# Two edge-list scatters of a graph network: GpSimd waits for all transfers sent so far at every eighth

### What does this kernel compute?

```python
def _L0_gnn_ref(input, edge_index, edge_weight, weight, bias):
    support = input @ weight
    row, col = edge_index[0], edge_index[1]                 # 50,000 edges
    msgs = support[col] * edge_weight[:, None]
    return segment_sum(msgs, row, num_segments=3125) + bias

def _L1_gnn_ref(h, adj, direction, W_forward, W_reverse, attn_forward):
    src, dst = adj[0], adj[1]                               # the same 50,000 edges
    messages = (h @ W_forward.T)[src] * direction[:, 0:1] + (h @ W_reverse.T)[src] * direction[:, 1:2]
    ...                                                     # softmax of scores per head, by dst
    return segment_sum(messages * norm, dst)                # per head

x = x + _L0_gnn_ref(xn, ...) + _L0_mix_ref(xn, ...)
x = x + _L0_ffn_ref(_layernorm(x), ...)                     # shared and top-2 private experts
x = x + _L1_gnn_ref(xn, ...) + _L1_mix_ref(xn, ...)
x = x + _L1_ffn_ref(_layernorm(x), ...)                     # a second graph of 32,768 edges, experts
```

### What does the change do?

The part's turn number and the wait before a part's reuse go. In their place, before every eighth transfer (but not before the first), GpSimd waits for all four semaphores at the count of everything sent so far. The functions are those shown above; both lists use them.

```diff
+RUN = 8
+
+
 def scatter_records(c, block, ctx, e, begin=0, end=None):
...
         for j in range(begin, end):
-            h, turn = (j - begin) % FLIGHT // HALF, (j - begin) // FLIGHT
+            h = (j - begin) % FLIGHT // HALF
             if j in e.heads:
                 pool.wait_ge(e.ranked, 2 + e.heads.index(j))
                 pool.sem_inc(turns, 1)
-            if turn and (j - begin) % HALF == 0:
-                pool.wait_ge(moved[h], 16 * HALF * turn)
+            if j > begin and (j - begin) % RUN == 0:
+                for part in range(PARTS_IN_FLIGHT):
+                    sent = sum((i - begin) % FLIGHT // HALF == part for i in range(begin, j))
+                    if sent:
+                        pool.wait_ge(moved[part], 16 * sent)
                 pool.sem_inc(turns, 1)
             pool.indirect_dma_start(e.slots, bass.IndirectOffsetOnAxis(e.rows[:, j:j + 1], 0), e.rec[:, j, :], None)\
                 .then_inc(moved[h], 16)
```

### Where does the old version spend its time?

One profiled execution on the slowest core, in us unless ns is written; L12 is line 12 of the kernel. 1 busy time (PEld: TensorE's weight loads), 2 busy tenths in 40 slices (PEclk: granted clock), 3 DMA queues, 4 the chain that ended last, 5 costly groups with the idle time before them and its releaser, 6 DMA issues. The chain is left out here.

```text
span 2922.0 us, 34528 instructions
## 1 busy us (share of the span) xinstructions
PE 2166.5 (74%) x9997; PEld 1672.7 (57%) x9997; DVE 1675.7 (57%) x4663; ACT 1185.0 (41%) x3151; POOL 2036.5 (70%) x2064
## 2 busy tenths in 40 slices
PE   0275472277766778999999997688877766999993
PEld 0054361144344437878888876455555545788882
DVE  8937889366679875111000125788887766342337
ACT  0111353255555532222222213699954444344432
POOL 4777777677777766777777533777777774777761
PEclk9996555588888876999999999899987876999996
DMA  2020000533333341356666633322222241111111
GB/s 65 2 63 2 6 3 2 194 105 105 105 104 102 103 94 36 118 161 199 196 196 199 190 105 93 92 53 53 53 52 53 52 48 10 29 35 32 17 19 46
DMA packets 173390, 233.34 MB, mean 80 GB/s; under 512 B 59819, under 2 KB 136622, under 8 KB 172206
## 3 DMA queue, kind: packets, MB, share of 16 engines
q0 software_dynamic: 73664, 103.00, 15.8%
q1 hardware_dynamic: 96888, 118.21, 13.0%
q10 hardware_dynamic: 2678, 10.29, 0.9%
HBM read 192.31 MB, written 39.04 MB: 79 GB/s over the span
## 5 line engine op out<-in xcount | busy, mean ns | idle before, releaser
L831 POOL DMA_INDIRECT slots_gnn<-rec_gnn,slot_row_gnn x782 | 771.5, 987 | 285.9 <-issue 232.3
L2408 POOL DMA_INDIRECT arena<-table,rec_gnn x440 | 456.1, 1037 | 162.0 <-issue 125.9
L1222 POOL DMA_INDIRECT rows_gnn<-support,xT x416 | 401.6, 965 | 132.7 <-issue 112.4
L1266 PE MATMUL banks<-rows_gnn,one_hot 128*128 128x256 f32 x832 | 302.2, 477 | 205.7 <-DMA rows_gnn<-support,xT 181.6
L1266 PEld LDWEIGHTS banks<-rows_gnn,one_hot 128*128 128x128 f32 x832 | 158.0, 223 | 329.8 <-DMA rows_gnn<-support,xT 192.8
L2984 POOL DMA_INDIRECT source_rows<-table_g,source_router x256 | 245.7, 960 | 78.0 <-issue 64.0
L2507 PE MATMUL banks<-weighted,one_hot 128*128 128x260 f32 x880 | 265.3, 454 | 3.6 <-DVE weighted L2604 2.7
L1871 ACT ACTIVATE hidden_private<-banks,b_private 128x256 f32<-128x256 f32 x256 | 107.5, 471 | 354.9 <-PE banks L1829 354.9
L1829 PE MATMUL banks<-slot_xT,w_private 128*128 128x256 f32 x1024 | 228.7, 382 | 1.7 <-DVE slot_xT L1885 1.7
L1841 PE MATMUL banks<-w_private,hidden_private 128*128 128x256 f32 x1024 | 226.1, 379 | 0.0
L2507 PEld LDWEIGHTS banks<-weighted,one_hot 128*128 128x128 f32 x880 | 186.4, 222 | 60.8 <-issue 26.1
(11 more groups left out here) (559 smaller groups left out, 3981.1 us busy)
## 6 DMA issues: line engine op xcount, KB each, us to landing
w_private<-in_w1p SPq DMA_DIRECT2D x32, 1024.0 KB
w_private<-in_w2p SPq DMA_DIRECT2D x32, 1024.0 KB, 7.6
slots_gnn<-rec_gnn,slot_row_gnn POOLq DMA_INDIRECT x782, 2.1
slot_x<-zero_rows ACTq DMA_DIRECT2D x8, 1024.0 KB, 11.2
slot_rows<-slot_x SPq DMA_DIRECT2D x32, 256.0 KB, 7.5
slot_y<-slot_out SPq DMA_DIRECT2D x32, 256.0 KB, 2.2
arena<-table,rec_gnn POOLq DMA_INDIRECT x440
rows_gnn<-support,xT POOLq DMA_INDIRECT x416, 2.8
```

Source lines behind the costliest of these rows:

```text
L831: pool.indirect_dma_start(e.slots, bass.IndirectOffsetOnAxis(e.rows[:, j:j + 1], 0), e.rec[:, j, :], None)\
L1222: pool.indirect_dma_start(e.rows_in[:, k, :], None, table, bass.IndirectOffsetOnAxis(row, 0))\
L1266: mm = pe.matmul(bank_of(k // per), hot[:, k, :], e.rows_in[:, row, :], start=k % per == 0, stop=k % per == per - 1)
L2408: pool.indirect_dma_start(c.raw[:, t % RAW_RING, :], None, c.table1, bass.IndirectOffsetOnAxis(row, 0))\
```

### How fast was the old version?

| | |
|---|---|
| time, median of 3 runs (lowest to highest) | 2917.07 us (2916.69 to 2919.62) |
| profiled execution: its time, its span | 2923.78 us, 2922.0 us |
| PE (TensorE) busy | 2166.5 us (74%) |
| DVE (VectorE) busy | 1675.7 us (57%) |
| ACT (ScalarE) busy | 1185.0 us (41%) |
| POOL (GpSimd) busy | 2036.5 us (70%), 2064 instructions |
| record scatters (L831), 782 transfers | 771.5 us busy, mean 987 ns; 285.9 us idle before them |
| mean granted TensorE clock | 0.854 of full speed |

### Faster or slower?

The edit cost 6.9% of the run time.

| | before | after |
|---|---|---|
| time, median of 8 runs each | 2918.63 us (2916.06 to 2925.09) | 3120.08 us (3116.3 to 3131.76) |
| ratio after to before, 95% interval | | 1.0694 (1.0679 to 1.071) |
| profiled execution, span | 2922.0 us | 3122.6 us |
| GpSimd busy | 2036.5 us | 2038.7 us |
| idle before the record scatters | 285.9 us | 546.4 us |

The account below looks back on a forecast made before the run. GpSimd's issue of record transfers, one every 1.26 us, was taken as the bound. 2917 us plus 77 us (first list) plus 9 us (second list, after idle time and fetch waits) gave 3003 us, range 2968 to 3035 us.

Parts of the forecast that it names:

- The first scatter lies on the path: End of the first scatter: no other engine is close behind, so every microsecond added there is added to the span.
- A stop there costs 1.6 us, so 48 make 77 us: First list: 2.9 us from start to start in place of 1.26, at 48 stops, 77 us all on the path.
- the 2.1 us of landing: Each stop: the newest record transfer was taken to land 2.1 us after its issue.
- the 0.84 us until GpSimd starts again: Each stop: GpSimd's next instruction starts 0.84 us after the landing, as seen once after the node rows.
- A stop costs the same 1.6 us in the second list, 67 us for 42: Second list, its other 343 transfers: 42 stops at the first list's price add 67 us.
- The room of 53 us: Before the fetches of expert outputs at 1717.53 us: 53.33 us of GpSimd idle time absorbs second-list loss.
- a loss of 72 us to leave 19 us: Second list's end: moves from 1664 to about 1736 us, so the scatter ends 19 us too late for the fetches.
- the 10 us that were forecast: Fetches of expert outputs: they waited some 10 us for VectorE, which takes up part of the 19 us.
- 77 + 9 = 86 us: Whole kernel: 77 us from the first list plus about 9 us left of the second, on top of 2917 us.
- mostly hidden: Second list's first 48 transfers: 5 stops cost 8 us, most of it hidden behind the experts' start.
- The top of the range, near 3035 us: Whole kernel: the time if a stop costs 1.9 us.
- The way out that was named: Record scatters: a drained queue issues and lands its eight faster, leaving 2917 us; chance of faster 0.01, within 0.2% 0.02.

### Why was the prediction right in its direction and wrong in its size?

Predicted were 3003 us (2968 to 3035 us), measured 3120 us. The main cause of the 201 us: at every eighth transfer GpSimd now waits for the landing (the completion in memory) of the transfer that it has only just issued, and issues nothing meanwhile (a stop). The 95 stops add 260 us of idle time, of which 59 us are hidden or given back. With the wait left at the same places but the newest four transfers left in flight, the kernel took 2921.7 us against 2921.7 us before, ratio 0.9999.

1. **The first scatter lies on the path, with nothing close behind it.** Right. Its end moved by 92.9 us and TensorE's first matmul behind it by 93.0 us; with stops in the first list alone the kernel took 95.9 us more than the one before.

2. **A stop there costs 1.6 us, so 48 make 77 us.** Nearly right. A typical stop lengthens the step from one start to the next from 1.26 to 2.86 us, as forecast from the 2.1 us of landing and the 0.84 us until GpSimd starts again. The sum of 92.9 us is 1.9 us for each: the typical stops alternate between 1.91 us of idle time (the newest transfer's semaphore is the second of the four in order) and 2.07 us (it is the fourth), the second transfer behind a stop has a gap of about 2 us of its own at three places of this list, 104 transfers apart, and one stop beside a burst of 408 GB/s took 6.47 us. This term was 16 us too small.

3. **A stop costs the same 1.6 us in the second list, 67 us for 42.** This is the step that failed: the landing time in the sum was too short for this stretch. Measured: 159 us, 3.8 us for each; the 30 stops beside the experts' loads add 4.4 us each, which is what 4.8 us of landing gives (4.8 + 0.84 - 1.26), the 12 behind them 2.0 us. The page's median landing of 2.1 us for all 782 transfers was used in a stretch where the DMA engines move 186 GB/s, most of it expert weights; in the changed kernel landings there have a median of 4.8 us. With only a sixteenth of one weight matrix and an eighth of the other loaded (64 GB/s) a stop cost 2.5 us, and with still less loaded (43 GB/s) 2.0 us, one run each, while TensorE did the same work. The Trainium skill, in "DMA: Bandwidth & Descriptors", section "Issuing engines are not separate DMA queues", says that transfers started by different engines run on the same 16 DMA engines and interleave there; the trace agrees: records of 16 bytes land 2.7 us later while SyncE's loads run, and at 2.1 us again once they end. Whether the time goes in the DMA engines or in the memory behind them was not separated. The profile before had the warning. Its busy times by stretch give the DMA engines a share of 0.63 from 1231 to 1664 us, against 0.13 up to 560 us. Its list of DMA issues has no landing figure at all for the 343 record transfers of that stretch (the first list and the first 48 of the second have medians of 2.1 us), so the page's 2.1 us said nothing about it, while a bias load of 128 KB in the same list took 4.7 us (3.3 us in the run with 64 GB/s):

```profile
0.00:560.00 560.00, 223.45 (x1788) 170.46 (x1788) 416.38 (x954) 123.24 (x238) 401.12 (x408) 0.71 0.13 38
1231.00:1664.00 433.00, 426.95 (x2038) 375.24 (x2037) 43.04 (x63) 99.90 (x240) 328.61 (x343) 0.99 0.63 186
...
slots_gnn<-rec_gnn,slot_row_gnn POOLq DMA_INDIRECT x343
b_private<-in_b SPq DMA_DIRECT2D x28, 128.0 KB, 4.7
```

4. **The room of 53 us, GpSimd's idle time before it fetches the experts' outputs, takes up most of the second list's loss.** The room was right: the idle time went from 53.3 to 2.2 us. It was enough for a loss of 72 us to leave 19 us, and is far too little for 166.8 us (7.6 from the first 48 transfers, 159.2 from the rest). 166.8 - 51.1 = 115.7 us are left. The fetches gave back 8 us of these, since they waited 7.1 us for VectorE in place of 17.1 us, close to the 10 us that were forecast. With stops in the second list alone the kernel took 100 us more than before.

5. **The sum.** 92.9 + 7.6 + 159.2 - 51.1 - 8.0 = 200.6 us, where 77 + 9 = 86 us were forecast. Of the 115 us that were missed, 92 us are the second list's stops (159 in place of 67) and 16 us the first list's. Some 7 us are left. The first 48 transfers' stops were called mostly hidden, and yet 5 us of them stood in the 72 us by which the second list's end was to move; they lost 9.2 us, and 7.6 us of it reach transfer 48, so 2.6 us more than counted. The first fetch can't start before 3.2 us after the last transfer's start, which took about 2 us of the room, and the fetches gave back 2 us less than forecast. The top of the range, near 3035 us, was that of stops at 1.9 us in both lists: the first list cost just that, and the second was dearer than any case that was considered.

6. **The way out that was named, that a drained queue makes up for the stop,** is ruled out: the instruction takes 0.96 us behind a stop as before it, and GpSimd's busy time on the record scatters went from 771.5 to 772.5 us.

The Trainium skill, in the same page's section "Anatomy of one DMA — SWDGE (gpsimd) path", puts the fixed cost of a DMA at about 2.0 us and most of that into the confirmation that the last byte has landed. An estimate from that figure is about 2 us from issue to landing for transfers as small as these. The trace agrees where the DMA engines are quiet, with a minimum and median of 2.1 us for transfers of 2 KB in the first list, and differs beside the experts' loads, with a median of 4.8 us.

### What carries over to other kernels?

A wait for the transfer just issued costs its landing plus the restart, less the one issue interval that passes anyway; a wait for one that lies four or more issues back cost next to nothing in the first list here (one wait of 1.7 us beside the burst), and 15 us in the second, which the room of 53 us hid. Before such a wait is priced, look for the landing time in its own stretch and not in the page's median: with 188 GB/s of other traffic the small transfers landed more than twice as late (4.8 us in place of 2.1 us). Where the profile has no landing there, take the DMA engines' busy share as the warning and widen the range. Then hold the whole loss against the idle time in front of the next user of that engine: once the room is used up, all that was underestimated goes into the time.

### What did the runs show of the hardware that was not expected?

- Transfers of 128 records of 16 bytes land with a median of 2.1 us after issue beside 43 GB/s (one run), and of 4.8 us (up to 6.7 us) beside 188 GB/s. The traffic need not be near its highest rate for that: twelve microseconds of the same trace moved 408 GB/s.
- In the kernel before, 186 GB/s of traffic leave GpSimd's issue interval untouched at 1.26 us, though with the waits asking only for transfers four or more places back eight of 42 still had to wait 1.2 to 2.75 us there. So transfers land late in that stretch, and their rate does not fall.
- Every 104 transfers a second gap stands before the second transfer behind a stop (2.03 us at 214.75 us, 1.80 us at 379.29 us, 2.03 us at 544.71 us, and three times 2.03 us in the second list). The kernel before has none. Its cause was not tested.
